# Attention stage of a four-layer graph network: landing waits move from POOL to SP, the ring of gathered rows goes from 8 to 16 groups, gates are read eight at a time

## The chip, the cores and the metric

One core of a Trainium2 chip runs the whole program in one launch. The metric is the device time of that launch in microseconds (us). A second look at the same program, with the hardware profiler on, gives the trace from which all rows below come.

## What is computed

Four graph layers follow one another on 6250 nodes of 64 features and 206250 directed edges sorted by destination: a scatter mean with a two-layer perceptron, a mean over neighbours with a dense layer, an attention layer, and a layer with three relations. The change touches the attention layer alone. Of its reference this much matters:

```python
h = (x @ W_att).reshape(n, H, D)                 # H = 8 heads, D = 64
a_src = einsum('nhc,hc->nh', h, att_src);  a_dst = einsum('nhc,hc->nh', h, att_dst)
e = a_src[src] + a_dst[dst]                      # one logit per edge and head
e = where(e > 0, e, 0.2 * e)
m = segment_max(e, dst);  e = exp(e - m[dst])
s = segment_sum(e, dst);  alpha = e / (s[dst] + 1e-16)
out = segment_sum(alpha[:, :, None] * h[src], dst)
att_out = out.mean(axis=1) + bias_att
```

For each edge a row of the source node has to be fetched from main memory by its index, and the weighted rows of one destination summed.

## The kernel before

The stage is one block of the program in which all five engines run their own loops and meet only at semaphores. Edges lie in 1612 tiles of 128. Eight tiles (`QUAD`) make a **group**; there are 202 groups, and they are what GpSimd (POOL) fetches. The 128 edges of each tile are also cut at destination blocks into pieces, and eight pieces make a **unit**: there are 252 units, and a unit is one turn of the four other engines. So there are about 1.25 units to a group. Units run in rounds of 6 (`RING`, 42 rounds).

POOL issues one indirect DMA per tile (L2234, called a gather below): 128 rows of 77 floats from the table `att_row_table` to a ring `gathered` of 8 groups (`TRING`; the trace calls it `tile_rows`). Ahead of a group it does two things. From the ninth group on it loads a gate (L2227), the number of units that have to be summed before this place of the ring is free, and waits until PE's semaphore `s_sum` has it. And before the first gather of group g it waits for the landing of all eight gathers of group g-1 (`landed`, L2223) and then adds one to `s_there`, which tells ScalarE (ACT) that a group has come.

A turn for unit j on the other engines:

- PE loads the eight places in the ring of unit j-2 into registers (L2215), then `spread` (L2328, logits of unit j to the edges, signals `s_y`), `turn_tags` (L2317, unit j+1, signals `s_tag`), `sums` (L2342, two halves, unit j-2, signal `s_first` and `s_sum`), `turn_exps` (L2350, unit j-1, signals `s_turn`).
- ACT loads the places of unit j+2 and the count of groups that it needs (L2215, L2248), then `tags_out` (L2265), `prob_out` (L2285, unit j-2, waits for `s_turn`), `slope` (L2271), `exps` (L2278, L2279), and `logit_tags` (L2257, unit j+2, waits for `s_there`).
- DVE adds the destination's logit (L2391, waits for `s_y`), takes the leaky maximum (L2395), the running maxima (L2399 to L2417) and the running sums of unit j-3 (L2440, wait for `s_first` and `s_sum`).
- SP stores the running sums of a unit (L2484, 264 KB).

The gate is released by `s_sum`, that is by the sums of a unit, two turns after its logits. Semaphores and program order alone set the order of the work.

Of the kernel before, what the change touches and what calls it, by code (L numbers as in the profile page):

```python
# [29 lines left out]
TRING = 8  # L30
TSEMS = 4
SUMS0 = 2
SPLITS = 3
# [111 lines left out]
def build(nc, x, src, dst, edge_attr, edge_type, w0a, b0a, w0b, b0b, w1, b1, watt, att_s, att_d, batt, wf1, bf1, wf2,  # L145
# [57 lines left out]
    with top:  # L203
# [1471 lines left out]
        place = sb("piece_places_and_need", [1, NQ, QUAD + 1], i32, maps)  # L1675
        gate = own_lse[0:1, 2 * 4 * BD * HEADS:2 * 4 * BD * HEADS + NG2 * P].bitcast(i32)
# [7 lines left out]
        with ExitStack() as ctx:  # L1684
# [79 lines left out]
            with nc.Block() as block:  # L1764
                @block.sync
                def _(e):
# [15 lines left out]
                    with nc.allow_non_contiguous_dma(reason="from a column for each piece to one row"):  # L1782
# [6 lines left out]
                    e.dma_start(place[:, :, 0:QUAD], place_d[0:1, 0:NQ * QUAD].rearrange("n (j r) -> n j r", r=QUAD))\  # L1789
                     .then_inc(s_where, 16)  # L1790
                    with nc.allow_non_contiguous_dma(reason="the last piece of each unit"):
                        e.dma_start(place[:, :, QUAD:QUAD + 1],
                                    place_d[1:2, 0:NQ * QUAD].rearrange("n (j r) -> n j r", r=QUAD)[:, :, QUAD - 1:QUAD])\
                         .then_inc(s_where, 16)
# [210 lines left out]
                def _(e):  # L2005
# [35 lines left out]
                    e.scalar_tensor_tensor(gcnt[:, :], gcnt[:, :], float(QUAD * (1 + SUMS0)), gidx[:, :], ALU.add, ALU.add)\  # L2041
                     .then_inc(s_gate, 1)
                    e.wait_ge(s_gate, NG2 + 1)
                    e.tensor_scalar(gate_i[:, :], gcnt[:, :], float(QUAD * (1 + SUMS0)), None, ALU.max).then_inc(s_gate, 1)
# [118 lines left out]
        with ExitStack() as ctx:  # L2163
# [14 lines left out]
            (s_there, s_pace, s_neq, s_as, s_tag, s_tagc, s_y, s_small, s_wrap, s_exp, s_turn, s_prob, s_sum, s_first, s_half,  # L2178
             s_begun, s_step, s_run, s_slope) = (sem(f"l2_{n}") for n in (
                "tiles_there", "pace", "node_tags", "logit_tags", "tags_t", "tags_copied", "logits", "small", "wrapped", "exps",  # L2180
# [26 lines left out]
            def tiles_of(g):  # L2207
                return min(QUAD, T - g * QUAD)

# [8 lines left out]
            with nc.Block() as block:  # L2218
                @block.gpsimd
                def _(e):  # L2220
                    def landed(g):
                        e.wait_ge(s_tile[g % TSEMS], 16 * sum(tiles_of(m) for m in range(g % TSEMS, g + 1, TSEMS)))
                        e.sem_inc(s_there, 1)  # L2223

                    for g in range(TU):
                        if g >= TRING:
                            units = e.value_load(gate[0:1, g:g + 1], min_val=1 + SUMS0, max_val=NQ + SUMS0)  # L2227
                            e.wait_ge(s_sum, units)
                            e.sem_inc(s_pace, 1)
                        for r in range(tiles_of(g)):  # L2230
# [9 lines left out]
                def _(e):  # L2240
# [46 lines left out]
                    def turn(i, u):  # L2287
# [5 lines left out]
                        if real(i, u):  # L2293
                            slope(i, u)
# [698 lines left out]
```

## Time and profile before

| what | value |
|---|---|
| time before, median of 3 runs | 9000.38 us (9000.07 to 9010.99) |
| the profiled execution, its own time | 9006.84 us |
| its span in the trace | 9005.1 us, mean granted TensorE clock 0.678 |
| attention stage, first gather to last sum | 3631.8 to about 6359 us |
| POOL busy over the span | 5748.2 us (64%) |
| DVE busy over the span | 5555.1 us (62%) |
| PE busy over the span | 4902.3 us (54%) |

The shares are means over all four layers. The stage of the change has about 2727 us of the span; in it no engine is busy all the time.

### The profile page before, as it was taken

What the parts mean: (1) busy time and instruction counts of PE and PEld (TensorE: products, weight loads), DVE (VectorE), ACT (ScalarE), POOL (GpSimd) and SP (SyncE); (2) the same over time, 40 slices, a digit from 0 to 9 for tenths busy, and PEclk for the clock granted to TensorE, in tenths of its full rate; (3) what the DMA queues carried; (4) which work ended last, traced back from release to release, by engine and by line L of the source; (5) the groups of instructions that cost most, each with busy time, mean ns of one, the idle gap of its engine ahead of it and who ended that gap; (6) DMA issues with size and microseconds to landing.
All of it is one profiled execution on the core that took longest, in us unless ns stands there. A gap on an engine that the chain in (4) does not pass through costs nothing. (4 is left out here: it accounts for less than half of the span.)

```text
span 9005.1 us, 122775 instructions
## 1 busy us (share of the span) xinstructions
PE 4902.3 (54%) x31076; PEld 3734.3 (41%) x31077; DVE 5555.1 (62%) x15810; ACT 4156.5 (46%) x10358; POOL 5748.2 (64%) x5190
## 2 busy tenths in 40 slices
PE   5988888886699985466666666666740000000001
PEld 3555545443588874355555555555730000000001
DVE  6999999996799984577777777777831111111111
ACT  4877787774477662344444444444232222222221
POOL 4888888887355554555555555555157777777775
PEclk9999999998799996555555555555555555555555
DMA  4444444444111112222222222222312111111111
GB/s 116 73 69 74 74 71 71 72 74 74 35 22 22 22 22 41 48 49 50 50 49 48 49 50 49 49 49 47 90 41 52 46 46 46 46 50 46 46 46 41
DMA packets 630394, 476.29 MB, mean 53 GB/s; under 512 B 521510, under 2 KB 536950, under 8 KB 620160
## 3 DMA queue, kind: packets, MB, share of 16 engines
q0 software_dynamic: 291264, 195.81, 17.8%
q1 hardware_dynamic: 336734, 272.89, 10.2%
q10 hardware_dynamic: 2304, 6.55, 0.2%
q8 instruction: 34, 0.56, 0.0%
q14 instruction: 58, 0.48, 0.0%
HBM read 292.89 MB, written 181.97 MB: 53 GB/s over the span
## 5 line engine op out<-in xcount | busy, mean ns | idle before, releaser
L2234 POOL DMA_INDIRECT tile_rows<-att_row_table,src_by_tile x1612 | 1520.9, 943 | 1153.3 <-issue 533.8
L1235 POOL DMA_INDIRECT rows_l<-relation_table,idx x1612 | 1672.0, 1037 | 578.6 <-issue 560.6
L964 POOL DMA_INDIRECT acc<-val,idx x1116 | 1722.0, 1543 | 398.1 <-issue 316.4
L737 PE MATMUL banks<-part 128*128 128x490 bf16 (+1 forms) x7440 | 1570.5, 366 | 217.9 <-DVE part L819 209.3
L1250 DVE TENSOR_TENSOR_SCAN sums_by_feature<-same_by_feature,banks 128x1728 f32<-128x1728 f32 x62 | 232.7, 3754 | 2004.0 <-issue 1045.4
L2342 PE MATMUL banks<-tile_rows,prob 128*128 x4032 | 938.5, 417 | 813.5 <-ACT prob L2285 569.4
L1277 PE MATMUL banks<-run,link 128*128 128x64 f32 x98 | 22.9, 377 | 2317.6 <-issue 2317.6
L2342 PEld LDWEIGHTS banks<-tile_rows,prob 128*128 128x128 f32 x4032 | 871.1, 323 | 896.9 <-issue 896.7
L737 PEld LDWEIGHTS banks<-part 128*128 128x128 bf16 x7440 | 694.3, 97 | 996.9 <-DVE part L819 270.3
L1277 PEld LDWEIGHTS banks<-run,link 128*128 128x128 f32 x98 | 23.1, 319 | 2317.9 <-issue 2317.9
L1386 POOL DMA_INDIRECT gathered_rows<-h_table,gathered_index x600 | 577.0, 962 | 492.2 <-issue 314.5
L895 ACT ACTIVATE digit_distance<-iota_row,dst_digits_negated 128x128 bf16<-128x128 f32 (+1 forms) x3224 | 868.9, 358 | 2.2 <-ACT dst_digits_negated L884 0.2
L1206 ACT COPY banks<-sums_by_feature 128x64 f32<-128x64 f32 x62 | 17.8, 287 | 1505.7 <-DMA rows_l<-relation_table,idx 1505.7
L2391 DVE TENSOR_TENSOR banks<-banks,piece_att_dst 128x1024 f32<-128x1024 f32 x252 | 310.6, 1232 | 612.1 <-remote 528.4
L1440 DVE TENSOR_SCALAR hot_code<-columns_bf,codes 128x196 bf16<-128x196 bf16 x2400 | 679.5, 287 | 0.0
L1542 ACT CAST counts<-banks 128x784 bf16<-128x784 f32 x650 | 522.8, 815 | 337.3 <-PE banks L1591 220.1
L1439 DVE TENSOR_SCALAR hot_src_lo<-columns_bf,codes 128x128 bf16<-128x128 bf16 x2400 | 643.6, 271 | 51.7 <-ACT codes L1503 34.0
L819 DVE SCALAR_TENSOR_TENSOR part<-banks,src_digits,part 128x490 bf16<-128x490 f32 x992 | 671.8, 719 | 0.0
L1616 PE MATMUL banks<-counts,h_parts 128*128 128x208 bf16 x4900 | 622.2, 273 | 1.5 <-issue 1.4
L2440 DVE SCALAR_TENSOR_TENSOR kept_l<-kept_l,fade,banks 128x65 f32<-128x65 f32 x2016 | 565.8, 281 | 69.8 <-issue 8.9
L2285 ACT COPY prob<-banks 128x1024 f32<-128x1024 f32 x252 | 255.4, 1013 | 647.2 <-DMA quad_sums<-run 602.3
L1616 PEld LDWEIGHTS banks<-counts,h_parts 128*128 128x128 bf16 x4900 | 490.8, 102 | 22.4 <-issue 3.4
(409 smaller groups left out, 10239.0 us busy)
## 6 DMA issues: line engine op xcount, KB each, us to landing
src_rows<-src_by_column SPq DMA_DIRECT2D x63, 1152.0 KB
piece_sums<-kept_l SPq DMA_DIRECT2D x252, 264.0 KB
running_sums<-run SPq DMA_DIRECT2D x62, 832.0 KB
attr<-in_edge_attr SPq DMA_DIRECT2D x61, 624.0 KB
tile_rows<-att_row_table,src_by_tile POOLq DMA_INDIRECT x1612
rows_l<-relation_table,idx POOLq DMA_INDIRECT x1612
acc<-val,idx POOLq DMA_INDIRECT x1116
gathered_rows<-h_table,gathered_index POOLq DMA_INDIRECT x600
```

What stands on the lines that cost most here:

```text
L737: last = e.matmul(ps[a][:, 0:ZW[a]], place0[(h * NZ + m) % 2][:, a, :], spread0[(h * NZ + m) % 2][n].rearrange("p b f -> p (b f)")[:, 0:ZW ...
L819: last = e.scalar_tensor_tensor(spread0[b][n], bc(ps[7][:, 0:ZB].unsqueeze(2), [P, ZB, W0]), dig[h][:, m, ZA:ZA + 1], bc(t.unsqueeze(1), [ ...
L895: last = e.activation(gap[n][:, r - a, :], iota[:, 0:w], ACT.Square, bias=away[n][:, r:r + 1])
L964: e.indirect_dma_start(acc_d[k], bass.IndirectOffsetOnAxis(ap=idx[h][:, r:r + 1], axis=0), val[h][:, r, :], None, compute_op=ALU.add).then ...
L1235: e.indirect_dma_start(gbuf[h][:, r, :], None, table, bass.IndirectOffsetOnAxis(ap=idx[h][:, r:r + 1], axis=0))\
L1386: e.indirect_dma_start(grow[s][:, u, :], None, h1_d, bass.IndirectOffsetOnAxis(ap=gidx[s][:, u:u + 1], axis=0))\
L1439: e.tensor_scalar(hlo[slot(q)][:, u, :], cols[:, 0:P], code[s][:, 0, n:n + 1], None, ALU.is_equal)
L1440: last = e.tensor_scalar(hcd[slot(q)][:, u, :], cols[:, :], code[s][:, 1, n:n + 1], None, ALU.is_equal)
L1616: last = e.matmul(ps[4 + 1 - s][:, 0:BN * HT], parts4[:, m // 2, m % 2 * 2 * D:(m % 2 + 1) * 2 * D], table[1 - s][:, :, m // 2 * BN:(m // ...
L2234: e.indirect_dma_start(gathered[:, g % TRING, r, :], None, hx_d, bass.IndirectOffsetOnAxis(ap=src_col[:, t:t + 1], axis=0))\
L2342: last = e.matmul(summed(r), prob[u % 2][:, r, :], flat[:, bass.ds(cols[r], W1)], start=True, stop=True)
L2440: e.scalar_tensor_tensor(kept[u][:, r, 0:W1], earlier, fade[u % 2][:, r:r + 1], summed(r), ALU.mult, ALU.add).then_inc(done, 1)
```

## The change

- **Ring.** `TRING` is 16 instead of 8, so POOL may be 16 groups ahead of the sums. The lists that say which units free a place are computed for 16.
- **POOL.** It no longer waits for the group before, and no longer signals `s_there`. Before group g it waits for the landing of group g-4, which used the same one of four landing semaphores. Four gathers more are issued at the start (one for each semaphore, into the last place of the ring), and the last group is filled up to eight gathers: 1620 gathers in place of 1612. Gates are loaded eight at a time, and a gate then costs two register operations.
- **SP.** It waits for the landings (four waits and one signal `s_there` per unit, `there`), six units ahead of the store of the same turn.
- **ACT.** It no longer loads a count, waits for `s_there` to reach the unit's number, and loads its eight places behind `prob_out` instead of at the start of the turn.
- **PE.** It loads its eight places behind `turn_tags` instead of at the start of the turn.
- The lists of places and of needs are two arrays instead of one, loaded before the stage.

```diff
-TRING = 8
+TRING = 16
 TSEMS = 4
 SUMS0 = 2
+GATES = 8
+AHEAD = 6
...
                 @block.gpsimd
                 def _(e):
-                    def landed(g):
-                        e.wait_ge(s_tile[g % TSEMS], 16 * sum(tiles_of(m) for m in range(g % TSEMS, g + 1, TSEMS)))
-                        e.sem_inc(s_there, 1)
-
+                    def gather(t, to, k):
+                        e.indirect_dma_start(to, None, hx_d, bass.IndirectOffsetOnAxis(ap=src_col[:, t:t + 1], axis=0))\
+                         .then_inc(s_tile[k], 16)
+
+                    for k in range(TSEMS):
+                        gather(k, gathered[:, TRING - 1, k, :], k)
                     for g in range(TU):
                         if g >= TRING:
-                            units = e.value_load(gate[0:1, g:g + 1], min_val=1 + SUMS0, max_val=NQ + SUMS0)
-                            e.wait_ge(s_sum, units)
+                            if g % GATES == 0:
+                                gates = loaded(gate[0:1, g:g + GATES], mybir.EngineType.Pool, 1, NQ)
+                            e.wait_ge(s_sum, (gates[g % GATES] & 511) + SUMS0)
                             e.sem_inc(s_pace, 1)
-                        for r in range(tiles_of(g)):
-                            if g and r == 0:
-                                landed(g - 1)
-                            t = g * QUAD + r
-                            e.indirect_dma_start(gathered[:, g % TRING, r, :], None, hx_d,
-                                                 bass.IndirectOffsetOnAxis(ap=src_col[:, t:t + 1], axis=0))\
-                             .then_inc(s_tile[g % TSEMS], 16)
-                    landed(TU - 1)
+                        if g >= TSEMS:
+                            e.wait_ge(s_tile[g % TSEMS], 16 * QUAD * (g // TSEMS) + 16)
+                            e.sem_inc(s_pace, 1)
+                        for r in range(QUAD):
+                            gather(min(g * QUAD + r, T - 1), gathered[:, g % TRING, r, :], g % TSEMS)
...
                     def turn(i, u):
-                        where = places(*at(i, u, 2)) if real(*at(i, u, 2)) else None
                         if real(i, u):
                             tags_out(i, u)
                         if real(*at(i, u, -2)):
                             prob_out(*at(i, u, -2))
+                        if real(*at(i, u, 2)):
+                            load_places(*at(i, u, 2))
                         if real(i, u):
                             slope(i, u)
...
                     def turn(i, u):
-                        cols = places(*at(i, u, -2)) if real(*at(i, u, -2)) else None
                         if real(i, u):
                             spread(i, u)
                         if real(*at(i, u, 1)):
                             turn_tags(*at(i, u, 1))
+                        cols = places(*at(i, u, -2)) if real(*at(i, u, -2)) else None
                         if real(*at(i, u, -2)):
                             sums(*at(i, u, -2), cols)
...
+                    def there(groups):
+                        n = groups & 255
+                        for k in range(TSEMS):
+                            e.wait_ge(s_tile[k], (((n + (TSEMS - 1 - k)) >> 2) << 7) + 16)
+                            e.sem_inc(s_pace_sp, 1)
+                        e.sem_inc(s_there, 1)
...
-                    with e.Fori(0, ROUNDS) as i:
+                    for n in loaded(need[:, 0:AHEAD], mybir.EngineType.SP, 1, TU):
+                        there(n)
+                    with e.Fori(0, ROUNDS - 1) as i:
+                        needs = loaded(need[:, bass.ds(i * RING + AHEAD, RING)], mybir.EngineType.SP, 1, TU)
                         for u in range(RING):
-                            j = i * RING + u
-                            e.wait_ge(s_run, j + 3)
-                            e.dma_start(piece_d[bass.ds(j * QUAD, QUAD), :, :].rearrange("k p f -> p k f"),
-                                        kept[u][:, :, :]).then_inc(s_kept[u], 16)
+                            there(needs[u])
+                            store(i, u)
+                    for u in range(RING):
+                        store(ROUNDS - 1, u)
```

On POOL the place is the start of the stage. Before, 64 gathers (the eight groups of the ring) stand ahead of the first gate, and each group has a gate load of its own:

```order
130 L2234 DMA tile_rows<-att_row_table,src_by_tile 128x77 x64
131 L2227 TENSOR_LOAD block_logits
132 L2227 ISA x2
133 L2234 DMA tile_rows<-att_row_table,src_by_tile 128x77 x8
134 L2227 TENSOR_LOAD block_logits
135 L2227 ISA x2
```

The same place of the changed kernel:

```order
130 L2220 DMA tile_rows<-att_row_table,src_by_tile 128x77 x132
131 L2213 TENSOR_LOAD block_logits
132 L2229 REGISTER_ALU x2
133 L2220 DMA tile_rows<-att_row_table,src_by_tile 128x77 x8
134 L2229 REGISTER_ALU x2
135 L2220 DMA tile_rows<-att_row_table,src_by_tile 128x77 x8
```

Now 132 gathers (four, and sixteen groups) stand ahead of the first gate, and only every eighth group has a load ahead of it. The waits themselves are not printed here; they ride on the first gather of a group.

On ACT the place is one turn. Before, two loads (the count of L2248 and the eight places of L2215) stand ahead of `tags_out`:

```order
661 L2248 TENSOR_LOAD piece_places_and_need
662 L2248 ISA x2
663 L2215 TENSOR_LOAD piece_places_and_need
664 L2265 COPY tags_t_l_1<-banks 128x256
665 L2285 COPY prob<-banks 128x1024
666 L2271 ACTIVATE edge_logit<-banks 128x1024
```

And in the changed kernel, where `tags_out` is L2262, `prob_out` L2282 and `slope` L2268:

```order
728 L2262 COPY tags_t_l_0<-banks 128x256
729 L2282 COPY prob<-banks 128x1024
730 L2213 ISA
731 L2213 TENSOR_LOAD piece_place
732 L2267 ISA
733 L2268 ACTIVATE edge_logit<-banks 128x1024
```

One load is left, and it has moved from ahead of `tags_out` to between `prob_out` and `slope`.

## Rows read from the trace of the kernel before

**Rows 1.** Engine, line, waited for: total us, times, longest; the attention stage

```profile
ACT prob L2285 <- DMA quad_sums<-run: 602.3, 153, 6.4
POOL tile_rows L2234 <- issue: 533.8, 1439, 2.6
DVE banks L2391 <- remote: 528.4, 151, 5.4
ACT tags_t_l L2265 <- issue: 488.3, 250, 4.8
POOL tile_rows L2234 <- PE banks L2342: 279.2, 46, 7.4
POOL tile_rows L2234 <- DMA tile_rows<-att_row_table,src_by_tile: 216.7, 90, 6.0
ACT tags_l L2257 <- POOLq L2223: 40.4, 5, 16.9
```

**Rows 2.** Busy time in stretches: first 166 us, middle, after the last gather

```profile
core 0: us, PE busy (x) PEld busy (x) DVE busy (x) ACT busy (x) POOL busy (x), PEclk, DMA share, GB/s
3631.00:3797.00 166.00, 72.16 (x369) 64.04 (x370) 86.32 (x203) 53.60 (x169) 101.91 (x108) 0.50 0.33 52
3797.00:6281.00 2484.00, 1530.44 (x7891) 1374.53 (x7889) 1831.23 (x4450) 1027.12 (x3016) 1418.97 (x1504) 0.53 0.29 49
6281.00:6358.00 77.00, 59.66 (x311) 53.29 (x310) 68.21 (x177) 36.28 (x92) 0.00 (x0) 0.57 0.16 36
```

**Rows 3.** Timeline of POOL: group starts, second and eighth gathers

```profile
start us, us, engine line op out<-in xcount [idle before <-releaser]
4537.30 0.94 POOL L2234 DMA_INDIRECT tile_rows<-att_row_table,src_by_tile  x1 [7.40 <-PE banks L2342]
4538.55 0.95 POOL L2234 DMA_INDIRECT tile_rows<-att_row_table,src_by_tile  x1 [0.30 <-issue]
...
4549.71 0.94 POOL L2234 DMA_INDIRECT tile_rows<-att_row_table,src_by_tile  x1 [2.73 <-DMA gathered_rows<-h_table,gathered_index]
...
4558.44 0.94 POOL L2234 DMA_INDIRECT tile_rows<-att_row_table,src_by_tile  x1 [0.30 <-issue]
4561.68 0.94 POOL L2234 DMA_INDIRECT tile_rows<-att_row_table,src_by_tile  x1 [2.29 <-DMA tile_rows<-att_row_table,src_by_tile]
...
4573.68 0.94 POOL L2234 DMA_INDIRECT tile_rows<-att_row_table,src_by_tile  x1 [2.31 <-issue]
...
4590.50 0.94 POOL L2234 DMA_INDIRECT tile_rows<-att_row_table,src_by_tile  x1 [7.14 <-PE banks L2342]
```

**Rows 4.** Timeline of all engines in the same two groups

```profile
4538.98 1.03 PE L2328 MATMUL banks<-tags_t_l,pick 128*128 128x128 bf16 x8 [0.85 <-DVE max_step L2417]
...
4540.14 1.23 DVE L2391 TENSOR_TENSOR banks<-banks,piece_att_dst 128x1024 f32<-128x1024 f32 x1
...
4548.95 1.01 ACT L2285 COPY prob<-banks 128x1024 f32<-128x1024 f32 x1 [2.00 <-DMA quad_sums<-run]
...
4550.41 1.02 ACT L2271 ACTIVATE edge_logit<-banks 128x1024 f32<-128x1024 f32 x1 [0.44 <-DVE banks L2391]
...
4553.56 1.91 PE L2350 MATMUL banks<-ident,run 128*128 128x128 f32 x8
...
4555.83 0.37 ACT L2265 COPY tags_t_l<-banks 128x256 bf16<-128x256 bf16 x1 [2.16 <-issue]
...
4556.33 1.03 PE L2328 MATMUL banks<-tags_t_l,pick 128*128 128x128 bf16 x8 [0.86 <-issue]
...
4560.87 1.01 ACT L2285 COPY prob<-banks 128x1024 f32<-128x1024 f32 x1 [4.67 <-DMA quad_sums<-run]
4561.06 1.23 DVE L2391 TENSOR_TENSOR banks<-banks,piece_att_dst 128x1024 f32<-128x1024 f32 x1 [3.56 <-remote]
```

**Rows 5.** Timeline of DVE behind the last gather: one L2391 per unit

```profile
6291.46 1.23 DVE L2391 TENSOR_TENSOR banks<-banks,piece_att_dst 128x1024 f32<-128x1024 f32 x1
...
6299.78 1.23 DVE L2391 TENSOR_TENSOR banks<-banks,piece_att_dst 128x1024 f32<-128x1024 f32 x1
...
6307.94 1.23 DVE L2391 TENSOR_TENSOR banks<-banks,piece_att_dst 128x1024 f32<-128x1024 f32 x1
...
6315.90 1.23 DVE L2391 TENSOR_TENSOR banks<-banks,piece_att_dst 128x1024 f32<-128x1024 f32 x1
```

**Rows 6.** Timeline 3470 to 3520, an earlier stream of gathers without waits

```profile
3475.83 3.25 PE L1868 MATMUL banks<-w,pair_t 128*128 128x64 f32 x14
...
3478.87 1.70 PE L1880 MATMUL banks<-ident,h_nodes 128*64 128x128 f32 x7
3479.42 0.94 POOL L1819 DMA_INDIRECT pair<-quad_sums,quad_row  x1 [0.30 <-issue]
3480.67 0.94 POOL L1819 DMA_INDIRECT pair<-quad_sums,quad_row  x1 [0.30 <-issue]
...
3506.61 0.62 DVE L2082 TENSOR_TENSOR before_relu<-banks,b 128x448 f32<-128x448 f32 x1 [30.93 <-remote]
...
3515.86 0.95 POOL L1824 DMA_INDIRECT piece_self_logit<-dst_padded,piece_start  x1 [0.30 <-issue]
3517.81 0.58 ACT L1962 COPY h_t<-banks 64x512 f32<-64x512 f32 x1 [41.56 <-DMA accumulator<-acc]
```

**Rows 7.** Timeline 2190 to 2275, another stream of 50 gathers without waits

```profile
2195.93 1.01 POOL L1026 DMA_INDIRECT src_ints_and_floats<-src_padded,quad_first_edge  x1 [7.93 <-POOLq L652]
...
2215.43 5.34 PE L1169 MATMUL banks<-both_t,w0a 112*128 112x512 f32 x8 [1.76 <-issue]
...
2219.24 1.26 ACT L1130 ACTIVATE hidden_t<-banks,b0a 128x512 f32<-128x512 f32 x2 [3.29 <-issue]
...
2220.60 3.30 PE L1178 MATMUL banks<-w0b,hidden_t 128*128 128x64 f32 x28
...
2258.41 0.94 POOL L1026 DMA_INDIRECT dst_digits<-dst_padded,quad_first_edge  x1 [0.30 <-issue]
...
2266.17 0.62 DVE L1080 TENSOR_TENSOR x_nodes<-x_nodes,banks 128x448 f32<-128x448 f32 x1 [45.81 <-remote]
```

## What the change will do

> **What bounds the stage now.** I read the list of waits of the stage first, then busy times by stretch, then the timelines of POOL and of all engines, and last two earlier stretches in which POOL streams gathers without waiting. No engine is full: in the middle of the stage [rows 2] DVE is busy 1831 of 2484 us (74%), POOL 57%, PE 62%. Behind the last gather DVE is busy 68.2 of 77 us (89%), and a unit takes 8.2 us (three steps of L2391 [rows 5], 24.4 us). While POOL gathers, a unit takes longer. Four groups start at 4537.3, 4549.7, 4561.7 and 4573.7, and the next four at 4590.5 [rows 3]: 53.2 us for four groups, which are five units (252 units to 202 groups), so 10.64 us a unit. Why 10.64 and not 8.2 decides the case.
>
> POOL's part: a gather every 1.25 us (0.94 busy and 0.30), so eight are 10.0 us; then 2.3 to 2.7 us for the landing; and at every fourth group 7.1 to 7.4 us for `s_sum` [rows 3]. The waits say it too: 46 times on PE's sums, 279 us [rows 1]. POOL thus waits for the units, not the units for POOL: ACT's `logit_tags`, the only reader that waits for landed groups, did so 5 times, 40 us in all [rows 1].
>
> The units wait for PE's signals. PE's `spread` that starts at 4538.98 ends at 4540.01, and DVE's L2391 follows at 4540.14. The one that starts at 4556.33 ends at 4557.36, and L2391 starts only at 4561.06, after 3.56 us idle; ACT's `prob_out`, for which `turn_exps` had ended at 4555.47, starts at 4560.87 after 4.67 us [rows 4]. The first pair lies 3 us after a group's first gather, the second 7 us. Both late readers start together, some 2.5 us after that group's eighth gather began (4558.44), before the next group's first [rows 3]. I call this a held signal. The trace's lists name it as DVE waiting 528 us, 151 times, on "remote", and ACT 602 us, 153 times, on a DMA that ran in another layer [rows 1]; 151 waits over 252 units, none of them behind the last gather [rows 5].
>
> So the question for the change is what a signal of PE does while POOL streams on without a stop. Two earlier stretches show it, in which gathers follow each other every 1.25 us and POOL waits for nothing. In one, PE's L1868 ends at 3479.1 and L1880 at 3480.6; their readers start at 3506.6 and 3517.8, after 27 and 37 us, the second 2 us after the last gather began [rows 6]. In the other, L1178 ends at 2223.9, and its reader starts at 2266.2, 42 us later and 8 us after the last gather; L1169 of the same stream was read at 2219.2, 4 us after its start [rows 7]. So streams hold signals too, for longer than a group does, though not from their start.
>
> The Trainium skill (Perfetto Trace Analysis, Tensor Engine Instruction) says that a matmul's reported end is worked out from its size, and that its semaphore is pushed only when PSUM has acknowledged the write. By this page the matmuls themselves might be late instead of their signals, and POOL would have no part in it; that is weighed as the fourth rival.
>
> **The change, part by part.** All sums are made against the profiled execution (9006.8 us, 6.5 above the median of the runs).
>
> *Landing wait.* It is removed from POOL: 201 times 2.0 us (2.3 less the 0.30 that any gather has), some 400 us of POOL's idle time. It shortens the stage only if POOL is the bound. POOL alone would need 1620 x 1.25 = 2024 us. The wait four groups back costs nothing: a group lands 2.3 us after its last gather, and the fourth last one began 40 us before. POOL then does not stop until its ring is full.
>
> *Filling of the ring.* 132 gathers (16 groups and the four extra) run without a gate, 165 us, against 64 now. Today's first 166 us hold 86.3 us of DVE's work [rows 2], at 7.84 us a unit (1831 / 2484 x 10.64) 11 units. In a wait-free stream signals are released 27 to 42 us after their matmuls in [rows 6, 7], say 35 apart: 165 / 35, about 5 units. Six units lost cost 6 x 10.64 = +64 us. Bounds: 0, if holds stay as they are now in the first groups, and 11 x 10.64 = +117 if nothing goes through. I take +64, nearest to the two streams.
>
> *Ring full.* Then POOL waits at the gate of nearly every group, and its queue runs empty there. In a group signals are held from some point between 3 and 7 us on [rows 4], and released 2.4 us behind the eighth gather's start (8.75 after the first), so at 11.2, the sum that opens the next gate with them; a next group begins 0.8 us behind a release (4560.87 and 4561.68, [rows 3, 4]): 12.0 us for a step of one unit. Where a gate needs two units, today's extra is 7.1 to 7.4 less 2.3, 5 us: 17.0. Three and one of these are 53.0 us, against 53.2 now. So the rate stays, +0. It can be worse: where two groups run on together, 20.0 + 2.4 + 5 = 27.4 us stand against 26.6, 3% of the 222 units in between, +71 us at most. It can be better if the loads help, below.
>
> *End.* The last gathers are issued 20 units (16 groups) before the end instead of 10, so ten more units take 8.2 us instead of 10.64: -24 us. This is the certain gain of the ring. Its other bound is 0, if the last units find the ring not full.
>
> *Extra gathers.* Four at the start, 4 x 1.25 = +5 us; the four at the end lie beside the last 20 units.
>
> *Loads.* ACT idles 488 us, 250 times, ahead of `tags_out` [rows 1], 2.0 us each, for its register loads. One of two is dropped, the other goes between `prob_out` and `slope`. There it is not free: `slope` starts 1.46 us after `prob_out` (4550.41 and 4548.95, [rows 4]), `prob_out` takes 1.01, so a load of 1.5 to 2.0 us delays `slope` by 1.1 to 1.6 us. From a released `prob_out` to the next `tags_out` the chain gains 2.0 - 1.1 to 1.6, 0.4 to 0.9 us. PE's load is covered today by the wait for `tags_out`, since `spread` starts 0.13 us behind that copy's end (4556.20 and 4556.33), and later by the wait for `prob_out`. `spread` then ends at 6.8 to 7.2 us of a group instead of 7.65 (4557.36 less 4549.71), which I take to be still inside the hold. I take 0; the other bound is 0.9 x 222 = -200 us, if the release didn't set the pace.
>
> *Gates and SP.* POOL's 194 loads stood under the gate wait or in the queue ahead, as the 0.30 us between gathers show; 0. SP does four waits per unit that have mostly passed, six units early; 0 at the lower bound, and at the upper a store that is late by one turn, covered by six buffers.
>
> Sum: +64 + 0 - 24 + 5 = +45 us: 9051.8 in the profiled execution, **9045 us** as the runs go. Its own range is 8975 (no unit lost, -19, a little from the loads) to 9175 (+117 + 71 - 24 + 5 = +169).
>
> **Rivals.**
> 1. *No holds at all.* If it is POOL's waiting with gathers behind it that holds the signals, the stage is bound by DVE, 252 x 8.2 = 2066 us plus some five turns to fill (41), against 2727: -620, 8387 in the profiled execution, about **8380**. For it: the first half of both streams let signals through [rows 7]. Against it: their second half, in which POOL did not wait either.
> 2. *Fewer holds.* The loads bring `spread` forward, and some signals pass. Halfway between 10.64 and 8.2 is 9.42 us a unit: 1.22 x 252 = -307, 8693 as the runs go, from 8550 to 8950. For it: a signal 3 us into a group is read at once [rows 4], so the hold has an edge that a shorter chain can reach. This is the case that most probably turns the sign; it decides from the point at which the units gain over 0.3 us each.
> 3. *Every gate is late.* With POOL ready sooner, a gated group costs 17.0 us each time: 165 + 186 x 17.0 + 164 = 3491, +764, about **9760**; at a third of the groups that now pass, 46 more, it is 46 x 5 = +230. Against it: a release also sets the sums free.
> 4. *PE is late itself*, not its signals, and POOL has no part in it. Then units keep 10.64 us whatever POOL does, and only the end and the start count: -24 + 5 = -19, about **8980** as the runs go. Against it: L2391 waits for nothing of the kind behind the last gather, at a granted clock of 0.57 against 0.53 [rows 2].
>
> **Numbers.** Chances: the forecast 0.50, rival 1 0.13, rival 2 0.20, rival 3 0.10, rival 4 0.07. A difference under 0.2% (18 us) can't be told from none here. The forecast's own range lies 0.06 below, 0.10 within and 0.34 above; with rivals 1, 2 and part of 4 (0.04) faster has 0.43; same 0.10 + 0.03 = 0.13; slower 0.34 + 0.10 = 0.44. Since the signs are even, the range reaches from rival 1's upper part to above the forecast's own range, 8400 to 9200.
>
> **What would show it.** Right: POOL's first 132 gathers in one stream, with DVE idle 27 us and more at L2391 inside it; then POOL waiting on PE's sums at most groups, with none of the 2.3 us landing waits; five units in about 53 us; 20 units of 8.2 us behind the last gather. Wrong: L2391 without idle time while POOL streams (rival 1), a unit under 10 us (rival 2), or waits of 7 us at every group (rival 3). The forecast stands on two streams of another layer's code; it fails if what held those signals was something that this stage doesn't have.

## The result: 3.45% slower

The changed kernel takes 9312.8 us (median of 8 runs, 9301.0 to 9324.3), the kernel before 9001.8 us on the same chip (8 runs). The ratio is 1.0345, with a 95% interval of 1.0334 to 1.0356. The sign is the forecast's, the size is not: 9045 us was forecast, and 9312.8 lies above the range's upper end of 9200. The profiled execution took 9320.5 us with a span of 9318.8.

The stage, from the first gather to the last running sum, went from 2727.8 to 3035.9 us, +308; it starts 5 us later. The list of waits of the stage after the change (engine, line, waited for: total us, times, longest), where L2390 is L2391 of before, L2282 is L2285, L2341 is L2342 and L2220 is L2234:

```profile
ACT prob L2282 <- DMA quad_sums<-run: 876.5, 131, 63.3
DVE banks L2390 <- remote: 861.3, 133, 53.2
POOL tile_rows L2220 <- PE banks L2341: 716.1, 87, 24.7
...
POOL tile_rows L2220 <- issue: 499.7, 1482, 8.7
```

Against [rows 1], POOL no longer waits for landings, and its waits for PE's sums at the gates have risen from 46 with 279 us to 87 with 716 us. Another 50 waits of POOL, 139 us, stand in the full list under a DMA of another layer; each of them ended with an event of `s_sum`, so they are waits at gates too. DVE waits for held signals about as often as before (133 times for 151), but 861 us instead of 528, and the longest is 53 us where it was 5.

Busy time of PE, PEld, DVE, ACT and POOL in three stretches (filling of the ring, middle, behind the last gather), beside [rows 2]:

```profile
core 0: us, PE busy (x) PEld busy (x) DVE busy (x) ACT busy (x) POOL busy (x), PEclk, DMA share, GB/s
3637.00:3839.00 202.00, 25.25 (x142) 21.95 (x142) 33.67 (x75) 22.34 (x79) 134.12 (x143) 0.53 0.25 39
3839.00:6520.00 2681.00, 1440.78 (x7811) 1342.47 (x7812) 1806.46 (x4403) 998.77 (x2990) 1393.79 (x1478) 0.58 0.25 45
6520.00:6673.00 153.00, 113.56 (x617) 104.87 (x615) 139.64 (x354) 74.95 (x208) 0.60 (x1) 0.60 0.16 35
```

In its first 202 us DVE is busy 33.7, about four units' worth; before it was 86.3 of 166. In the middle DVE's share fell from 74% to 67%. Behind the last gather there are now 153 us instead of 77, and DVE is busy in 91% of them.

DVE's L2390 (one per unit), the last of POOL's 132 gathers without a gate (3800.70) and its first gated one, from two timelines:

```profile
3666.41 1.23 DVE L2390 TENSOR_TENSOR banks<-banks,piece_att_dst 128x1024 f32<-128x1024 f32 x1 [29.25 <-issue]
...
3690.10 1.23 DVE L2390 TENSOR_TENSOR banks<-banks,piece_att_dst 128x1024 f32<-128x1024 f32 x1 [16.88 <-remote]
...
3739.11 1.23 DVE L2390 TENSOR_TENSOR banks<-banks,piece_att_dst 128x1024 f32<-128x1024 f32 x1 [42.19 <-remote]
...
3800.70 0.94 POOL L2220 DMA_INDIRECT tile_rows<-att_row_table,src_by_tile  x1 [0.30 <-issue]
...
3821.02 1.23 DVE L2390 TENSOR_TENSOR banks<-banks,piece_att_dst 128x1024 f32<-128x1024 f32 x1 [53.17 <-remote]
...
3826.38 0.94 POOL L2220 DMA_INDIRECT tile_rows<-att_row_table,src_by_tile  x1 [24.74 <-PE banks L2341]
```

Three units start in the run of 132 gathers, the second and third after 17 and 42 us of waiting for PE's signals. The fourth starts after 53 us, at 3821.02, 20 us behind the start of the run's last gather: POOL had run out of places, and the signal still did not come at once. In the kernel before, twelve units start in the first 166 us. This is what the two streams of [rows 6, 7] had shown, in this stage and longer.

The steady part, POOL's gathers that did not follow at 0.30 us, and then the units on DVE, from the timelines:

```profile
5021.07 0.94 POOL L2220 DMA_INDIRECT tile_rows<-att_row_table,src_by_tile  x1 [7.20 <-PE banks L2341]
...
5033.44 0.94 POOL L2220 DMA_INDIRECT tile_rows<-att_row_table,src_by_tile  x1 [2.68 <-DMA gathered_rows<-h_table,gathered_index]
...
5061.56 0.94 POOL L2220 DMA_INDIRECT tile_rows<-att_row_table,src_by_tile  x1 [8.46 <-PE banks L2341]
...
5078.96 0.94 POOL L2220 DMA_INDIRECT tile_rows<-att_row_table,src_by_tile  x1 [7.72 <-PE banks L2341]
```

```profile
5023.81 1.23 DVE L2390 TENSOR_TENSOR banks<-banks,piece_att_dst 128x1024 f32<-128x1024 f32 x1
...
5032.93 1.23 DVE L2390 TENSOR_TENSOR banks<-banks,piece_att_dst 128x1024 f32<-128x1024 f32 x1 [0.76 <-remote]
...
5056.21 1.23 DVE L2390 TENSOR_TENSOR banks<-banks,piece_att_dst 128x1024 f32<-128x1024 f32 x1 [14.88 <-remote]
...
5064.51 1.23 DVE L2390 TENSOR_TENSOR banks<-banks,piece_att_dst 128x1024 f32<-128x1024 f32 x1
...
5073.46 1.23 DVE L2390 TENSOR_TENSOR banks<-banks,piece_att_dst 128x1024 f32<-128x1024 f32 x1 [0.68 <-remote]
...
5081.65 1.23 DVE L2390 TENSOR_TENSOR banks<-banks,piece_att_dst 128x1024 f32<-128x1024 f32 x1
```

From 5021.07 to 5078.96 are 57.9 us for four groups and five units, where [rows 3] had 53.2. Two of the four groups now run on as one of 16 gathers (5033.44 to the wait before 5061.56), and in that run only one step of a unit is made, of 23.3 us (5032.93 to 5056.21); the other four take 8.2 to 9.1. Of the 192 units that are counted next the same holds: from one wait of over 2 us on POOL to the next there are 42 double runs of 28.7 us on the mean, 38 single groups of 12 to 13 us and 33 of 17 to 19. Before, none of 153 groups ran on into another; 119 took 11 to 14 us and 34 took 14 to 18.

Counted by units, with the start of L2391 or L2390 of a unit less that of the first gather: the 25th unit starts at 301.7 us before and at 419.8 after (+118); the next 192 units take 2049.7 and 2256.5 us (10.68 and 11.75 us each, +207); from there to the stage's end are 376.4 and 359.6 us (-17). These three are the 308 us.

### The profile page after: what moved, and what is told of

Read it like the earlier page. It is cut to its first block and busy times, and to the rows that moved or that the text cites. A ratio compares the mean times of both kernels' runs of the same rounds, so it can differ in the third digit from the quotient of the medians.

```text
span 9318.8 us, 124213 instructions
## 1 busy us (share of the span) xinstructions
PE 4822.5 (52%) x31076; PEld 3712.2 (40%) x31077; DVE 5551.2 (60%) x15810; ACT 4137.3 (44%) x10358; POOL 5752.1 (62%) x5198
## 5 line engine op out<-in xcount | busy, mean ns | idle before, releaser
L2220 POOL DMA_INDIRECT tile_rows<-att_row_table,src_by_tile x1620 | 1528.5, 944 | 1380.8 <-PE banks L2341 716.1
L2341 PE MATMUL banks<-tile_rows,prob 128*128 x4032 | 896.5, 398 | 1369.6 <-ACT prob L2282 582.6
L2341 PEld LDWEIGHTS banks<-tile_rows,prob 128*128 128x128 f32 x4032 | 819.2, 303 | 1464.9 <-issue 1464.6
L2390 DVE TENSOR_TENSOR banks<-banks,piece_att_dst 128x1024 f32<-128x1024 f32 x252 | 310.3, 1231 | 890.5 <-remote 861.3
L2282 ACT COPY prob<-banks 128x1024 f32<-128x1024 f32 x252 | 255.0, 1012 | 1138.8 <-DMA quad_sums<-run 876.5
L2268 ACT ACTIVATE edge_logit<-banks 128x1024 f32<-128x1024 f32 x252 | 257.8, 1023 | 708.8 <-DVE banks L2390 558.3
```

The costliest lines, as they stand in the source:

```text
L2220: e.indirect_dma_start(to, None, hx_d, bass.IndirectOffsetOnAxis(ap=src_col[:, t:t + 1], axis=0))\
L2341: last = e.matmul(summed(r), prob[u % 2][:, r, :], flat[:, bass.ds(cols[r], W1)], start=True, stop=True)
```

## The experiments

Ratios are to the kernel before, timed on the same chip in the same job; the chips differ (its median was 9038, 9088, 9083, 9103 and 9098 us in the five jobs), so only ratios are compared across jobs. "Unit step" is the mean over the same 192 units, counted as above. "Longest hold" is the longest time in the stage from the end of a matmul of PE to the event of its semaphore.

| run | gathers in a run, and what ends it | ratio (95%) | unit 25 at, us | unit step, us | longest hold, us |
|---|---|---|---|---|---|
| before | 8, landing of the last | 1 | 302 | 10.68 | 6.7 |
| changed | until a gate is shut | 1.0345 (1.0334 to 1.0356) | 420 | 11.75 | 73 |
| e1 | 8, landing of the last | 1.0053 (1.0036 to 1.0070) | 317 | 11.00 | 7.3 |
| e2 | as changed, loads moved back | 1.0291 (1.0274 to 1.0309) | 417 | 11.60 | 72 |
| e3 | as changed, ring of 8 | 1.0277 (1.0260 to 1.0294) | 342 | 11.66 | 34 |
| e4 | two under way | 1.0232 (1.0215 to 1.0250) | 312 | 11.52 | 1.2 |
| e5 | three under way | 1.0072 (1.0047 to 1.0098) | 406 | 10.77 | 73 |
| e6 | four under way | 1.0304 (1.0287 to 1.0321) | 423 | 11.73 | 73 |
| e7 | before, ring of 16 | 1.0029 (1.0017 to 1.0042) | 318 | 11.06 | 7.3 |
| e8 | 3, landing of the last but one | 0.9965 (0.9952 to 0.9977) | 291 | 10.69 | 5.9 |
| e9 | 4, landing of the last but one | 1.0013 (1.0003 to 1.0023) | 326 | 10.95 | 22 |
| e10 | 6, landing of the last but one | 1.0114 (1.0094 to 1.0133) | 408 | 10.78 | 63 |
| e11 | 8, landing of the last but one | 1.0277 (1.0260 to 1.0295) | 427 | 11.67 | 79 |
| e12 | 5, landing of the last | 1.0076 (1.0062 to 1.0090) | 302 | 11.04 | 4.7 |
| e13 | 6, landing of the last | 1.0012 (1.0003 to 1.0021) | 293 | 10.90 | 5.2 |
| e14 | 7, landing of the last | 0.9922 (0.9908 to 0.9935) | 300 | 10.62 | 6.6 |
| e15 | 7, landing of the last, ring of 8 | 0.9872 (0.9855 to 0.9890) | 300 | 10.28 | 6.3 |

Theory: PE's signals are held while POOL runs gathers on without a pause, and longer in a longer run (the stream theory). Rivals: the load that the change put between `prob_out` and `slope` lengthens each turn (the load theory); the deeper ring itself costs (the lead theory).

### The landing wait back on POOL (e1)

```diff
-                        if g >= TSEMS:
-                            e.wait_ge(s_tile[g % TSEMS], 16 * QUAD * (g // TSEMS) + 16)
+                        if g:
+                            e.wait_ge(s_tile[(g - 1) % TSEMS], 16 * QUAD * ((g - 1) // TSEMS + 1) + 16)
```

> The changed kernel, but POOL waits for the landing of the group just before, as it did, instead of four groups back. Stream theory (PE's signals are held while POOL runs gathers on without a stop, and the longer the run the longer the hold): runs of eight again, 12.0 us a group at the gate-free places and 53 us for four groups, waits of POOL on PE's sums back near 280 us, the stall in the first 165 us gone; with the deeper ring's 20 units behind the last gather 8960 to 9010 us. Load theory (ACT's load between prob_out and slope lengthens each turn): 14.4 us a group stays, 9250 to 9300 us. Lead theory (the deeper ring itself costs): over 9200 us.

Measured 1.0053: some 85% of the loss is gone with this one wait put back, and all else of the change left in (ring of 16, SP's signals, the moved loads). Its waits:

```profile
DVE banks L2390 <- remote: 621.1, 189, 5.0
...
POOL tile_rows L2220 <- PE banks L2341: 259.7, 42, 7.5
```

DVE's longest wait for a held signal is 5.0 us again, and POOL's gate waits are back at 42 with 260 us. The stream theory stands; load and lead theory would have kept over 9200 us. But the run is 0.5% over the time before where the time before or up to 0.5% under it was expected; e7 takes that up.

### The loads back at the start of the turn (e2)

```diff
+                        if real(*at(i, u, 2)):
+                            load_places(*at(i, u, 2))
                         if real(i, u):
                             tags_out(i, u)
                         if real(*at(i, u, -2)):
                             prob_out(*at(i, u, -2))
-                        if real(*at(i, u, 2)):
-                            load_places(*at(i, u, 2))
```

PE's load was moved in the same way, to ahead of `spread`.

> The changed kernel, but the loads of the places stand at the start of the turn again on ACT and on PE. Stream theory: 9280 to 9340 us, 14.5 us a group as in the changed kernel. Load theory: the steady part goes back to 13.3 us a group, only the fill stays lost, 9060 to 9120 us.

Measured 1.0291, with unit steps of 11.60 us; the load theory would have 1.010 and 10.7. The loads are not the main cause. Between this run and the changed kernel lie 30 us over the 192 units and 0.5% by the ratios, which may be theirs, but the two kernels ran on different chips.

### A ring of 8 in the changed kernel (e3)

```diff
-TRING = 16
+TRING = 8
```

> The changed kernel with a ring of 8 groups. Stream theory: the first run is 68 gathers, 85 us, instead of 132, so some 60 to 80 us of the fill's loss come back, 14.5 us a group stays, and ten units less run at 8.1 us at the end: 9250 to 9300 us. Lead theory: 13.3 us a group, 9000 to 9050 us. Load theory: about as the stream theory.

Measured 1.0277. The 25th unit starts 78 us earlier than in the changed kernel (342 and 420), as 60 to 80 us were expected, and the unit step stays at 11.66. The lead theory, which had 1.00, falls.

### Two, three and four gathers under way (e4, e5, e6)

```diff
                         for r in range(QUAD):
-                            gather(min(g * QUAD + r, T - 1), gathered[:, g % TRING, r, :], g % TSEMS)
+                            t = g * QUAD + r
+                            if t >= 2:
+                                e.wait_ge(s_tile[(t - 2) % TSEMS], 16 * ((t - 2) // TSEMS + 1))
+                                e.sem_inc(s_pace, 1)
+                            gather(min(t, T - 1), gathered[:, g % TRING, r, :], t % TSEMS)
```

With it the extra gathers at the start and the wait four groups back fall away, and SP waits for `n << 5` on each semaphore. In e5 and e6 the 2 is 3 and 4.

> The changed kernel, but POOL issues a gather only when the one two before it has landed (one semaphore for every fourth gather), so that no more than two are under way and POOL never has a run queued; no extra gathers at the start. A gather lands 2.1 to 2.4 us after its start, so they still follow each other in 1.2 to 1.5 us. Stream theory, if it is gathers queued behind the one that runs that hold PE's signals: no waits of 4 us and more on DVE's first addition while POOL gathers, units of 8.2 to 9 us, 8400 to 8700 us. Stream theory, if any traffic of gathers holds them: no better than 9200 us, since gathers never stop. Load theory: 9200 us or more.

Measured 1.0232, which is 9211 us where before takes 9002. By the time alone this lies in the band of the theory that any traffic holds signals, and of the load theory (9200 or more), and far above the 8400 to 8700 of the other; the trace tells them apart:

```profile
ACT tags_l L2253 <- SPq L2484: 1093.6, 146, 21.9
...
POOL tile_rows L2220 <- DMA tile_rows<-att_row_table,src_by_tile: 930.9, 713, 4.2
PE banks L2326 <- ACT tags_t_l L2261: 854.0, 135, 13.2
DVE banks L2389 <- PE banks L2326: 841.4, 155, 35.3
```

DVE's waits on "remote" are not in the list any more. When each matmul's end is set against its semaphore's event, 13 of 1132 signals of PE in the stage came over 0.5 us late, none over 2 us; before it was 607 of 1077. So gathers under way do not by themselves hold signals, and the time came out in that band for another reason. What costs here is POOL: it waits 931 us for landings, its gathers follow at 1.79 us, and ACT waits 1094 us for tiles. Two rows of POOL show both kinds of its waits, the usual one and one that is twice as long:

```profile
5301.92 0.94 POOL L2220 DMA_INDIRECT tile_rows<-att_row_table,src_by_tile  x1 [0.92 <-DMA tile_rows<-att_row_table,src_by_tile]
...
5309.51 0.94 POOL L2220 DMA_INDIRECT tile_rows<-att_row_table,src_by_tile  x1 [2.03 <-DMA tile_rows<-att_row_table,src_by_tile]
```

This decides the fourth rival too, in which POOL has no part. The same matmuls, at a mean granted clock of 0.678 for the span (the kernel before has 0.678 too), signalled in time once POOL paused. The Trainium skill (Perfetto Trace Analysis, Tensor Engine Instruction) says that a matmul's reported end is worked out from the size of the instruction. No run here tells whether, beside a stream, it is the matmul's write that comes late or only its signal.

> As the run with two gathers under way, but with three. With two, 11 of some 1090 signals of PE were late, but POOL waited 931 us for landings and ran at 1.79 us a gather, so ACT waited 1094 us for tiles. Queue theory (signals are held while gathers stand queued behind a running one): three under way leave at most one queued, POOL runs at 1.3 to 1.4 us a gather, some signals are held again but for 1 to 2 us, units of 8.2 to 9.5 us: 8450 to 8750 us. If holds come back as soon as gathers follow one another without a gap: 9200 us or more, with waits of 10 us and more on DVE's first addition.

> As before, with four under way. Queue theory: POOL at 1.25 to 1.3 us a gather, a running gather always with one or two behind it, holds in between those of three under way and those of the changed kernel: 8400 us at best, 9300 us if the holds are back in full. Traffic theory (any gathers under way hold signals): 9200 us or more for three and four alike.

Measured 1.0072 and 1.0304, which are 9067 and 9275 us where before takes 9002: the first lies between the two expected bands, the second close to the 9300 of holds that are back in full. With three under way POOL's landing waits are down to 251 us, and the holds are back:

```profile
DVE banks L2389 <- remote: 613.1, 94, 51.8
...
POOL tile_rows L2220 <- DMA tile_rows<-att_row_table,src_by_tile: 251.2, 426, 2.6
```

There are fewer of them (94), yet up to 52 us long, and the queue theory's bound of 1 to 2 us is wrong. With three under way gathers follow one another at 0.30 us over many landings, since a landing takes less than three gathers: POOL's early stream is one of 104 gathers, and later most runs have five to eight, with a unit step of 10.77. Four under way are as good as no limit (11.73). This points to how long POOL goes on without a pause, rather than to the number under way; e8 to e11 test it.

### A ring of 16 in the kernel before (e7)

```diff
-TRING = 8
+TRING = 16
```

> The kernel before with nothing changed but a ring of 16 groups. If the run with the landing wait back on POOL lost its 49 us because a deeper ring takes longer to fill while each run of eight lets one unit pass: 30 to 60 us slower than before. If it lost them by SP's signals or by the loads: 10 to 30 us faster than before, by the ten more units behind the last gather.

Measured 1.0029, +26 us, between the two expectations' bands and nearer to the first. Its 25th to 72nd units show where: they take 562.9 us, in the kernel before 509.1. While the ring is not full POOL meets no gate, each run of eight lets one unit pass in 12 us, and the extra unit that a 7 us wait at a gate lets through is missing. A ring twice as deep takes longer to get there. That is most of what e1 had lost as well (558.1 us for the same units). Between e1 and e7 lies all the rest of the change (loads, SP's signals, gates, extra gathers): 0.24% of the time, some 22 us, on different chips.

### Runs of three, four, six and eight with a short pause (e8 to e11)

```diff
+                            if t and t % 3 == 0:
+                                e.wait_ge(s_tile[(t - 2) % TSEMS], 16 * ((t - 2) // TSEMS + 1))
+                                e.sem_inc(s_pace, 1)
```

This stands in e6's loop; 3 is 4, 6 and 8 in the others.

> The changed kernel with its gathers cut into runs of three: ahead of every third gather POOL waits until the gather two before it has landed (and always for the one four before). The pause is about 1 us instead of the 2.3 us of a full landing. Run theory (a hold needs a run of more than three or four gathers without a gap): nearly no late signals, POOL at 1.5 us a gather and the bound, 12.0 us a group in a steady flow, units 9.6 us: stage 2450 to 2550 us, 3% under the time before. Any-traffic theory: holds as in the run with three under way, about the time before or slower.

> Runs of four. Run theory: few late signals, POOL at 1.43 us a gather, 11.4 us a group, stage 2350 to 2450 us, 3 to 4% under the time before, the best of the four. If four are already too many: holds of several us, near the time before.

> Runs of six. Run theory: the pause of 1 us is too short to free what is held, or frees it late: holds of 4 to 8 us in most runs, about the time before, within 2% on either side. If any gap is enough to free held signals: POOL at 1.37 us a gather, 3 to 5% under the time before.

> Runs of eight, one group, with the short pause in place of the full landing. Run theory: as the changed kernel or up to 2% better than it, 1 to 4% over the time before, since the short pause frees only part of the held signals. If any gap is enough: at or under the time before.

Measured 0.9965, 1.0013, 1.0114 and 1.0277: the order is that of the run's length, and any gap is not enough. The run theory had runs of four as the best, with few late signals; instead the other case that was written down came, that four are already too many: 439 of 1092 signals of PE were over 2 us late, against 69 of 1041 with three. The gains forecast for three and four, 3% and 3 to 4%, came out as 0.35% and none, and with six the holds reached 63 us where 4 to 8 were expected. The run of three first, then the run of eight:

```profile
ACT tags_l L2256 <- SPq L2487: 683.2, 104, 20.1
POOL tile_rows L2220 <- DMA tile_rows<-att_row_table,src_by_tile: 651.1, 403, 4.5
DVE banks L2392 <- PE banks L2329: 554.1, 145, 7.6
```

```profile
DVE banks L2392 <- remote: 809.3, 122, 58.1
POOL tile_rows L2220 <- PE banks L2343: 628.7, 80, 16.3
```

With three, ACT waits for tiles and POOL for landings (683 and 651 us, a landing up to 4.5 us), and the holds no longer lead. With eight and a pause of 1 us, DVE waits up to 58 us, as in the changed kernel: the short pause does not free what is held, the full landing of e1 does.

### Runs of five, six and seven with the full landing (e12 to e14), and a ring of 8 (e15)

```diff
+                            if t and t % 7 == 0:
+                                e.wait_ge(s_tile[(t - 1) % TSEMS], 16 * ((t - 1) // TSEMS + 1))
+                                e.sem_inc(s_pace, 1)
```

> The changed kernel with runs of five gathers, and behind each run POOL waits for the landing of the last of them (2.3 us, as the kernel before does behind eight). POOL at (5 x 1.25 + 2.0) / 5 = 1.65 us a gather, 13.2 us a group, 10.6 us a unit. If one full landing frees all that was held and lets one unit pass: POOL is the bound, about the time before, 8980 to 9050 us on a chip where before is 9002 (ratio 1.00). If the pause of 1 us was as good: as the run of three with short pauses.

> The same with runs of six: POOL at 1.58 us a gather, 12.7 us a group, 10.1 us a unit; a release every 9.5 us. If each full landing frees one unit: units of 9.5 to 10.1 us instead of 10.64, 1 to 1.5% under the time before. If a unit misses a release now and then: within 0.5% of before.

> The same with runs of seven: POOL at 1.54 us a gather, 12.3 us a group; a release every 10.8 us. If each full landing frees one unit: units of 10.2 to 10.8 us, between the run of six and the kernel before, 0 to 1% under it.

Measured 1.0076, 1.0012 and 0.9922. Five is 0.2% above its band, six came as in the case of a missed release, and seven, which was to lie between six and the kernel before, is under both. With five and six the long waits are POOL's for landings and ACT's for tiles (796 and 490 us); the landing waits took longer than the 2.3 us reckoned with, up to 6 us. Seven is under the time before by 0.8%. Its units on DVE and the ends of three runs on POOL:

```profile
5002.56 1.23 DVE L2392 TENSOR_TENSOR banks<-banks,piece_att_dst 128x1024 f32<-128x1024 f32 x1 [2.31 <-remote]
...
5013.39 1.23 DVE L2392 TENSOR_TENSOR banks<-banks,piece_att_dst 128x1024 f32<-128x1024 f32 x1 [2.38 <-remote]
...
5024.11 1.23 DVE L2392 TENSOR_TENSOR banks<-banks,piece_att_dst 128x1024 f32<-128x1024 f32 x1 [2.29 <-remote]
...
5034.69 1.23 DVE L2392 TENSOR_TENSOR banks<-banks,piece_att_dst 128x1024 f32<-128x1024 f32 x1 [2.31 <-remote]
```

```profile
5002.99 0.94 POOL L2220 DMA_INDIRECT tile_rows<-att_row_table,src_by_tile  x1 [2.29 <-DMA tile_rows<-att_row_table,src_by_tile]
...
5013.69 0.94 POOL L2220 DMA_INDIRECT tile_rows<-att_row_table,src_by_tile  x1 [2.26 <-issue]
...
5024.40 0.94 POOL L2220 DMA_INDIRECT tile_rows<-att_row_table,src_by_tile  x1 [2.29 <-issue]
```

Each run of seven and its landing takes 10.7 us here, and each lets one unit start, 0.3 to 0.4 us ahead of the next run; 177 of the 251 unit steps are 10 to 11 us.

> The run of seven gathers and a full landing, with a ring of 8 groups instead of 16. With 16, three of four unit steps were 10 to 11 us, one per run of seven, until the ring was full at about unit 190; the last 60 units, with waits at gates in between, took 243 us for 24 instead of 253 to 262. If it is the wait at a gate that lets an extra unit through, a smaller ring brings it earlier: 240 to 250 us for 24 units from the start, at the cost of ten units less behind the last gather (25 us): ratio 0.985 to 0.990. If the ring's size doesn't matter: 0.992 to 0.996.

Measured 0.9872, within what was expected, with 242 to 254 us for 24 units from the 25th on (240 to 250 expected). This kernel beats both, by 1.3% and 4.6% (0.9872 / 1.0345 = 0.954; the two ratios are from different chips). The reading of e7, that a smaller ring brings the gates and their extra units earlier, fits here too. How each extra unit comes about there was not traced one by one.

## Why the prediction was right or wrong

- **What bounds the stage.** Right: units wait for held signals of PE, and POOL for the units. That a stream without waits holds them longer was read from [rows 6, 7] and was so: 42 and 53 us in the first run. e4 shows it from the other side: no run of gathers, 13 of 1132 signals late.
- **Landing wait.** Right that POOL's 400 us are not a gain; e1 shows that the wait had a use, since it frees the signals.
- **Filling of the ring.** Direction right, size wrong: +64 and +5 forecast, +118 measured by the 25th unit. Three units passed in the stream where five were reckoned, and the forecast let the hold end with the stream, where it went on for 20 us behind the last gather's start; its own [rows 7] have 8 us. The loss reached the bound that was given for none passing.
- **Ring full: the step that failed.** "So the rate stays, +0", with +71 as its bound; it was +207 over 192 units. The forecast took it that the gate's own wait would stop POOL behind nearly every group as the landing wait had done. That holds for single groups: 12.4 us (5021.07 to 5033.44) and 17.4 us (5061.56 to 5078.96) against 12.0 and 17.0. But where a second gate is open already, two groups run on as 16, and signals wait for the end of both. The forecast knew this case and priced it at 27.4 us for two groups against 26.6, a mean pair of the stage. It takes 28.1 us in the rows shown, as the signals come 4.0 us behind the last gather's start (5052.16, to 5056.21) and not 2.4; and what it displaces are two groups of 12.0: +4.1, and 57.9 us for the four groups instead of 53.2. Over the 192 units, 42 double runs of 28.7 us in place of two groups of 12.0 make +197, nearly all of the +207.
- **End.** Right in direction and nearly in size: -24 forecast, -17 measured from unit 217 on. Behind the last gather 17 units start instead of 8, at 7.9 to 8.4 us each.
- **Loads, gates, SP.** Taken as 0; e2 leaves 30 to 49 us for the loads (unit steps, ratios), and e1 beside e7 some 22 us for loads, gates and SP together.
- **Rivals.** No holds (8380) and fewer holds (8693) didn't occur. Rival 3 was nearest in number, 46 more late gates at +230 us; the list has 41 more. Its mechanism, that gated groups cost 17.0 us more often, wasn't the one: 33 groups of the 192 units took 17 to 19 us, where 34 had taken 14 to 18 before, and the dear stretch is the double run. Rival 4 falls with e4.
- **Range and sign.** The upper end was built from the forecast's own terms at their bounds (+169, and a little). The measured sum of the three parts is +308. That it is slower was forecast with 0.44 against 0.43 for faster, so the sign was close to a toss; its reason in the forecast, the filling, is 118 of the 308 us.

What is left open: what in the chip holds PE's signals. The runs show when (beside runs of four to eight gathers on POOL with a pause of 1 us for up to 22 to 79 us, of five to eight with a full landing for at most 7) and that a longer pause frees more, not by what path. Nor is one length of pause enough behind every run: from the start of a run's last gather to the last signal that it held pass 2.7 us behind runs of eight in the kernel before and 4.0 behind runs of 16 in the changed kernel (medians), 10.8 behind the first 68 gathers of e3 and 20.3 behind the first 132 of the changed kernel. A wait for the last landing has POOL start again after some 3.2 us (0.94 and 2.3), which covers the first of these alone. That a short pause frees fewer was measured with a pause of about 1 us alone.

## What to carry to other kernels

An idle wait on one engine may be what lets another engine's signals through: before removing it, look in the trace for stretches in which that engine runs without waits, and read there how late its neighbours start after their producers' ends. Where a stream of indirect DMAs on GpSimd runs beside TensorE's work, its length between two pauses is a size to be tuned like a tile's: with a ring of 8, seven gathers and a full landing were best, eight (the kernel before, which also has its loads and signals as they were) 1.3% worse, and no pause 4.1% worse (1.0277 / 0.9872, from different chips). And a worst case in a sum has to be set against what it replaces, not against the mean of the stage.

## What the runs showed of the hardware

- In and just behind a run of 132 indirect DMAs of GpSimd, one every 1.25 us, DVE waited up to 53 us for signals of TensorE's matmuls, and one signal came 73 us behind its matmul's end. Signals of DVE and ACT in the kernel before came 0.01 us behind their instruction's end (median of each).
- Held signals came together: in the changed kernel four of them, of four groups of matmuls, came within 0.29 us (5032.56 to 5032.85), in the order of their matmuls' ends.
- The longer the run, the longer the signals stayed held behind it: the last came 2.7 us behind the start of the last gather for runs of eight and 4.0 for 16 (medians), 10.8 for a run of 68 and 20.3 for one of 132.
- With at most two gathers under way, 13 of 1132 of TensorE's signals were over 0.5 us late. With three under way, 94 waits of DVE came to 613 us again.
- A pause of about 1 us every eight gathers left waits of DVE of up to 58 us; a full landing, 2.2 us and more, every eight gathers left 5.0 us as the longest.
- Two gathers under way gave 1.79 us a gather, against 1.25 for gathers that follow without a wait; single landings kept POOL waiting for up to 4.2 us in that run, and up to 6.0 us in the run of five.
